# Router columns computed inside a half-empty weight block, with a new order of work on every engine

### What is the reference?

```python
shared = square(relu(x @ w_fc_sh)) @ w_proj_sh                 # 192 hidden columns
scores = sigmoid(x @ router_w.T)                               # 8 experts
idx    = top_k(scores + balance_bias, 2)
tw     = scores[idx] / (scores[idx].sum() + 1e-20)
combine = one_hot(idx) * tw
h      = square(relu(einsum('nc,ech->neh', x, w1)))            # 8 x 192 hidden columns
out    = shared + sum over experts of combine * (h @ w2)
```

### What was edited?

The router's 8 columns now sit in columns 64 to 71 of the half-empty block, and that block is made first: hidden piece m = 0 is the half-empty block, and the others move up by one (`block_of`). Rows 64 to 71 of its PSUM bank hold the logits by expert; ScalarE takes their exponential into `er` (8 rows x 392 tokens), and the piece `router` turns `er` to tokens by four matmuls against an 8x8 identity. VectorE reads the result from PSUM. Relu, square, weighting and the outward product take 64 rows for m = 0. The order of the pieces on TensorE, ScalarE and VectorE, and the list of bank turns, are all written anew.

```diff
-C_W1 = C_RT + 8
+C_W1 = C_RT
+        RT_ROWS = slice(64, 72)
...
             def router_exp(it):
-                bank, = B.wait(act, it, "f1_r")
-                nc.scalar.activation(lr[:, :, :], ps[0:HALF, bank, 0:NT * 8].rearrange("p (t e) -> p t e", e=8),
-                                     ACT.Exp, scale=-1.0).then_inc(m_exp.sem, 1)
+                bank, = B.wait(act, it, "f1_h0")
+                nc.scalar.activation(er[RT_ROWS, :], ps[RT_ROWS, bank, 0:TT], ACT.Exp, scale=-1.0
+                                     ).then_inc(m_exp.sem, 1)
...
             def router(it):                                   (VectorE)
-                dve.wait_ge(m_exp.sem, m_exp.at(it))
+                bank, = B.wait(dve, it, "f1_r")
-                step(nc.vector.tensor_scalar(score, score, 1.0, None, ALU.add))
+                step(nc.vector.tensor_scalar(score, ps[0:HALF, bank, 0:NT * 8].rearrange("p (t e) -> p t e", e=8), 1.0,
+                                             None, ALU.add))
...
             def router(it):                                   (TensorE)
+                pe.wait_ge(m_exp.sem, m_exp.at(it))
                 bank, = B.claim(pe, it, "f1_r")
-                pe.wait_ge(xl["f1"].sem, xl["f1"].at(it))
-                pe.wait_ge(w_f1_in, 48 * (STEPS - 1) if whole(it, STEPS - 1) else 48 * it + 48)
                 for t in range(NT):
-                    last = rows(ps[0:HALF, bank, 8 * t:8 * t + 8], t, "R", 0, 8, back)
+                    last = mm(ps[0:HALF, bank, 8 * t:8 * t + 8], er[RT_ROWS, tok(t)], ident[RT_ROWS, RT_ROWS], True, True)
+            def block_of(m):
+                return (m - 1) % MOE_M
...
-                B.fill(features(one(bank), "R", 8 + 128 * m, back, it, None), f"f1_h{m}")
+                B.fill(features(one(bank), "R", 128 * block_of(m), back, it, None), f"f1_h{m}")
```

More of the change, by code:

```diff
@@ L598, in layers @@
[L598 to L602, removed]
@@ new lines, in layers @@
+            f0("qk4", 5), f0("qk5", 7), a1("k1", 2), a1("r4", 3), a1("S101A", 4, 5), a1("S101B", 0, 1),
+            f0("qk6", 2), f0("qk7", 6), f0("qk8", 4), a1("mx0", 5), a1("q2", 3), f0("qk9", 7), a1("v0", 5),
+            a1("v1", 2), a1("S110A", 0, 1), a1("S110B", 4, 5), a1("r5", 6), f0("qk10", 2), a1("S111A", 4, 5),
+            a1("S111B", 0, 1), f0("qk11", 6), a1("k2", 4), a1("mx1", 5), f0("v0", 0), f0("var", 7),
+            a1("S200A", 4, 5), a1("S200B", 2, 3), a1("S201A", 0, 1), a1("S201B", 6, 7), f0("v1", 4),
@@ new lines, in layers @@
+            a1("S120A", 0, 1), a1("S120B", 2, 3), a1("pv0", 5), f0("v2", 4), a1("S121A", 0, 1), a1("S121B", 6, 7),
+            a1("dt0", 5), f0("v3", 4), a1("S210A", 0, 1), a1("S210B", 2, 3), a1("mx2", 6), f0("v4", 7),
+            a1("bc0", 5), a1("S211A", 0, 1), a1("S211B", 2, 3), f0("v5", 7), a1("S220A", 0, 1), a1("S220B", 4, 5),
+            a1("pv1", 6), f0("v6", 7), f0("rs0", 2, 3, 0, 1), a1("dt1", 5), f0("v7", 6), f0("rs1", 7, 0, 1, 2),
+            a1("bc1", 3), x_of("a0", 5, 6), f0("S100", 0, 1), f0("S101", 2, 3), f0("S110", 6, 7), a0("q0", 5),
@@ new lines, in layers @@
+            a0("S100A", 2, 3), a0("S100B", 0, 1), a0("S101A", 4, 5), a0("S101B", 6, 7), f0("pv2", 2),
+            x_of("f1", 3, 0), f0("S151", 4, 5), a0("mx0", 1), a0("v0", 2), f0("mx2", 6), f0("den0", 7),
+            f0("S230", 4, 5), f0("S231", 6, 7), a0("S110A", 0, 1), a0("S110B", 2, 3), f0("dt0", 4), f0("pv3", 5),
+            f0("S240", 0, 1), f1("h0", 6), f0("den1", 7), a0("S111A", 0, 1), a0("S111B", 2, 3), f0("S241", 4, 5),
+            f0("bc0", 6), f0("bc1", 7), f0("S250", 0, 1), a0("S200A", 2, 3), a0("S200B", 4, 5), f0("dt1", 6),
@@ new lines, in layers @@
+            a0("v1", 7), a0("S201A", 2, 3), a0("S201B", 0, 1), f0("S251", 4, 5), f0("pv4", 6), a0("S120A", 4, 5),
+            a0("S120B", 2, 3), a0("mx1", 7), a0("S121A", 0, 1), a0("S121B", 4, 5), f0("bc2", 2), f1("h1", 3),
+            a0("pv0", 6), f0("bc3", 7), a0("S210A", 4, 5), a0("S210B", 0, 1), f1("h2", 3), a0("S211A", 0, 1),
+            a0("S211B", 4, 5), a0("mx2", 7), f1("h3", 3), f1("r", 0), f1("h4", 7), f1("h5", 3), f1("h6", 4),
+            a0("pv1", 1), f0("pv5", 7), f0("den2", 3), f1("c", 7), a0("S220A", 0, 1), a0("S220B", 4, 5),
@@ new lines, in layers @@
+            f0("dt2", 3), f1("cb0", 7), f1("cb1", 0), f1("cb2", 1), f1("h7", 4), f0("bc4", 5), f1("cb3", 3),
+            f0("bc5", 7), f1("cb4", 0), f1("h8", 1), f1("h9", 3), a0("S221A", 0, 1), a0("S221B", 4, 5),
+            f1("cb5", 3), f0("out0", 2), f0("out1", 6), a0("dt0", 2), f1("cb6", 6), a0("pv2", 7), a0("bc0", 2),
+            a0("dt1", 0), f1("h10", 1), f1("cb7", 4), f1("cb8", 5), f1("h11", 6), a0("bc1", 7), f1("cb9", 1),
+            a0("dt2", 0), f1("h12", 6), f1("h13", 2), f1("cb10", 4), f1("cb11", 5), f1("cb12", 1), f1("cb13", 0),
@@ L849, in relu @@
                 bank, = B.wait(act, it, f"f1_h{m}")
-                nc.scalar.activation(hid[:, TILE[m], :], one(bank), ACT.Relu).then_inc(m_relu.sem, 1)
+                rows_ = slice(0, 64 if m == 0 else 128)
+                nc.scalar.activation(hid[rows_, TILE[m], :], ps[rows_, bank, 0:TT], ACT.Relu).then_inc(m_relu.sem, 1)
             def square(it, m):
@@ L891, in body @@
                 a_weights(b, "a1", 1, 1, 1)
-                a_outputs(b, "a1", 1)
                 a_weights(b, "a1", 2, 0, 0)
                 a_weights(b, "a1", 2, 0, 1)
+                a_outputs(b, "a1", 1)
+                affine_q(f, 0)
+                affine_q(f, 1)
+                turned(nxt, "a0")
+                affine_q(f, 2)
+                affine_q(f, 3)
+                queries_keys(nxt, "a0", 0)
                 minus_max(f, 0)
+                gate_exp(f)
+                f_weights(f, 0, 0)
+                affine_q(f, 4)
                 a_weights(b, "a1", 2, 1, 0)
                 a_weights(b, "a1", 2, 1, 1)
+                queries_keys(nxt, "a0", 1)
+                affine_q(f, 5)
                 a_outputs(b, "a1", 2)
[L899 to L903, removed]
                 f_weights(f, 0, 1)
-                turned(nxt, "a0")
-                gate_exp(f)
                 f_weights(f, 1, 0)
@@ L939, in body @@
                 square(b, 0)
+                denominators(f, 1)
+                f_weights(f, 4, 1)
+                f_weights(f, 5, 0)
+                a_weights(nxt, "a0", 0, 0, 0)
+                a_weights(nxt, "a0", 0, 0, 1)
+                a_weights(nxt, "a0", 0, 1, 0)
+                f_weights(f, 5, 1)
+                a_weights(nxt, "a0", 0, 1, 1)
+                f_outputs(f, 4)
                 relu(b, 1)
                 square(b, 1)
+                a_outputs(nxt, "a0", 0)
+                a_weights(nxt, "a0", 1, 0, 0)
+                a_weights(nxt, "a0", 1, 0, 1)
                 relu(b, 2)
                 square(b, 2)
-                a_weights(nxt, "a0", 1, 0, 0)
-                shares(b)
-                a_weights(nxt, "a0", 1, 0, 1)
+                a_weights(nxt, "a0", 1, 1, 0)
+                a_weights(nxt, "a0", 1, 1, 1)
                 relu(b, 3)
@@ L953, in body @@
                 relu(b, 6)
+                a_outputs(nxt, "a0", 1)
                 square(b, 6)
+                f_outputs(f, 5)
+                denominators(f, 2)
+                shares(b)
+                a_weights(nxt, "a0", 2, 0, 0)
+                a_weights(nxt, "a0", 2, 0, 1)
                 relu(b, 7)
@@ L1257, in weigh @@
                 dve.wait_ge(m_sq.sem, m_sq.at(it, m + 1))
-                tt(hid[:, TILE[m], :], hid[:, TILE[m], :], one(bank), ALU.mult).then_inc(m_u.sem, 1)
+                rows_ = slice(0, 64 if m == 0 else 128)
+                tt(hid[rows_, TILE[m], :], hid[rows_, TILE[m], :], ps[rows_, bank, 0:TT], ALU.mult).then_inc(m_u.sem, 1)
             def body(f, b, nxt):
@@ L1262, in body @@
                 rotated(b, 1)
-                measure(nxt, "a0")
                 rotated(b, 2)
                 rotated(b, 3)
-                square(f, 0)
+                measure(nxt, "a0")
                 a_largest(b, "a1", 0, 0, 0)
                 a_largest(b, "a1", 0, 0, 1)
-                rotated(b, 4)
-                rotated(b, 5)
+                square(f, 0)
+                square(f, 1)
+                square(f, 2)
+                square(f, 3)
+                square(f, 4)
                 scale(nxt, "a0")
@@ L1273, in body @@
                 a_largest(b, "a1", 0, 1, 1)
+                rotated(b, 4)
+                square(f, 5)
+                a_minus(b, "a1", 0)
+                square(f, 6)
+                square(f, 7)
+                square(f, 8)
                 a_values(b, "a1", 0)
-                square(f, 1)
+                square(f, 9)
+                a_values(b, "a1", 1)
                 a_largest(b, "a1", 1, 0, 0)
                 a_largest(b, "a1", 1, 0, 1)
-                square(f, 2)
-                square(f, 3)
-                square(f, 4)
-                square(f, 5)
-                a_minus(b, "a1", 0)
+                rotated(b, 5)
```

(257 more changed lines are left out.)

177 lines of the change are left out of this document (48 added, 129 removed).

### What does the profiler show before the change?

How to read it: one execution, slowest core, us unless ns; L and a number is a source line. 1 busy time by engine, 2 the same in 40 slices (tenths; PEclk the granted TensorE clock), 3 DMA queues, 4 the chain that set the end, 5 groups by cost and what they waited for, 6 DMA issues and landing times.

```text
span 6383.2 us, 148676 instructions
## 1 busy us (share of the span) xinstructions
PE 6044.3 (95%) x57354; PEld 5003.9 (78%) x57354; DVE 3704.3 (58%) x8625; ACT 2506.5 (39%) x4160; POOL 600.1 (9%) x969
## 2 busy tenths in 40 slices
PE   3968999999999999999999999999999999999998
PEld 3856887778888787888887788888778888887787
DVE  2536556666555666655566665555666655566653
ACT  2323344334334433443344344334434443344342
POOL 4230000000000000000000000000000000000000
PEclk9979999999999999999999999999999999999999
DMA  5510110111011101101110111011001101110110
GB/s 210 191 36 3 45 41 23 45 45 45 28 45 45 41 23 45 45 28 45 45 41 23 45 45 45 28 45 41 35 34 45 45 28 45 45 41 23 45 43 5
DMA packets 78829, 291.06 MB, mean 46 GB/s; under 512 B 9130, under 2 KB 35950, under 8 KB 65936
## 3 DMA queue, kind: packets, MB, share of 16 engines
q1 hardware_dynamic: 78096, 280.63, 11.9%
HBM read 255.00 MB, written 25.59 MB: 44 GB/s over the span
## 4 chain that ended last, share of the span: by engine, by line
PE 84%; issue 3%; ACT 2%; DVE 2%; DMA 2%; SPq 1%; POOL 0%; DVEq 0%; ACTq 0%; POOLq 0%
PE ps L1402 77%; PE ps L1463 2%; PE ps L1456 2%; DMA hin<-patch_tokens 2%; PE ps L1449 1%; ACT aprobs L778 1%; PE ps L1438 1%; PE ps L1442 1%; ACT L778 1%; ACT L798 1%; DVE work L1128 0%; SPq L674 0%; DVE bnst L1018 0%; DVE h L1005 0%; DVE aprobs L1049 0%
## 5 line engine op out<-in xcount | busy, mean ns | idle before, releaser
L1402 PE MATMUL ps<-wK,work 128*98 128x192 f32 x5120 | 870.7, 326 | 0.0
L1402 PEld LDWEIGHTS ps<-wK,work 128*98 128x98 f32 x5120 | 825.7, 165 | 11.2 <-issue 9.6
L1072 DVE TENSOR_REDUCE amx<-ps 98x4 f32<-98x784 f32 x768 | 712.5, 967 | 150.8 <-PE ps L1402 147.0
L778 ACT ACTIVATE aprobs<-ps 98x784 f32<-98x784 f32 x768 | 594.5, 824 | 464.8 <-PE ps L1402 460.0
L1402 PE MATMUL ps<-work 64*98 64x196 f32 x6144 | 648.7, 338 | 3.9 <-DVE fmx L1135 2.2
L1402 PEld LDWEIGHTS ps<-work 64*98 64x98 f32 x6144 | 461.7, 161 | 118.5 <-issue 104.0
L1135 DVE TENSOR_REDUCE fmx<-ps 98x4 f32<-98x784 f32 x384 | 365.1, 972 | 241.3 <-PE ps L1402 241.2
L824 ACT ACTIVATE fprobs<-ps 98x784 f32<-98x784 f32 x384 | 317.1, 826 | 422.8 <-PE ps L1402 420.0
L1402 PE MATMUL ps<-k,q 32*98 32x196 f32 x6144 | 394.3, 347 | 38.3 <-DVE aprobs L1049 27.2
L715 POOL TENSOR_TENSOR vareps<-bnmv,eps 98x2 f32<-98x2 f32 x256 | 50.7, 198 | 3755.6 <-DVE bnmv L1023 3755.6
L1402 PE MATMUL ps<-q,k 32*98 32x196 f32 x6144 | 379.2, 347 | 22.1 <-DVE work L1128 13.7
(11 more groups left out here) (203 smaller groups left out, 12385.8 us busy)
## 6 DMA issues: line engine op xcount, KB each, us to landing
px<-in_px SPq DMA_DIRECT2D x100, 384.0 KB, 3.0
rA<-f_weights SPq DMA_DIRECT2D x30, 1159.0 KB, 5.0
rAl<-f_weights SPq DMA_DIRECT2D x30, 1159.0 KB, 7.5
rB<-f_weights SPq DMA_DIRECT2D x30, 1159.0 KB, 11.2
rA<-f_weights SPq DMA_DIRECT2D x31, 900.0 KB, 4.5
rAl<-f_weights SPq DMA_DIRECT2D x31, 900.0 KB, 6.3
rB<-f_weights SPq DMA_DIRECT2D x31, 900.0 KB, 9.3
hin<-patch_tokens SPq DMA_DIRECT2D x64, 147.0 KB
```

The source lines that it names most:

```text
L778: nc.scalar.activation(aprobs[0:HALF, slot:slot + 2, :], two(bank), ACT.Exp, scale=float(D) ** -0.5 if s == "a0" else 16.0 ** -0.5).then_i ...
L1072: nc.vector.tensor_reduce(amx[:, both(im), g % 2, c:c + 33:32].rearrange("p x j -> p j x"), two(bank).rearrange("p j (x k) -> p j x k", x= ...
L1402: return nc.tensor.matmul(out_, lhs, rhs, start=first, stop=last, skip_group_check=True)
```

### How fast was the old version?

| what | before |
|---|---|
| median of 3 runs | 6392.53 us (6389.72 to 6393.08) |
| the profiled execution's own time | 6385.04 us |
| its span | 6383.2 us |
| TensorE matmul, busy | 6044.3 us, 95%, 57354 instructions |
| TensorE weight loads, busy | 5003.9 us, 78% |
| VectorE busy | 3704.3 us, 58% |
| ScalarE busy | 2506.5 us, 39% |
| GpSimd busy | 600.1 us, 9% |
| mean granted TensorE clock | 0.977 |
| chain that ended last, by engine | PE 84%, issue 3%, ACT 2%, DVE 2%, DMA 2% |

### What did the forecast say?

TensorE was taken to bound the kernel. From 6392.5 us, 35 us of router matmuls and 52 us of clock came off, giving about 6306 us; the stated forecast was 6312 us, range 6270 to 6385 us.

### Did it help?

About level: a run takes 0.47% less time than it did.

| what | after | before |
|---|---|---|
| median | 6361.31 us (6354.72 to 6368.49, 6 runs) | 6392.81 us (6389.72 to 6394.93, 6 runs) |
| ratio to before | 0.9953, 95% interval 0.9940 to 0.9965 | |
| the profiled execution's own time | 6362.25 us | 6385.04 us |
| its span | 6360.5 us | 6383.2 us |
| mean granted TensorE clock | 0.985 | 0.977 |

The kernel is faster by 31.5 us, 0.5%; about 81 us were forecast.

A forecast was written before the change was run, and what follows sets the result against it.

The forecast's parts named there:

- TensorE bounds the kernel: Where the change acts, TensorE is busy in 95% of the span, so work taken from it shortens the step nearly one for one.
- The router's own matmuls, 35 us: On TensorE, 20 router matmuls (1.8 us per step) go, four small ones (0.7 us) come: 35 us less over 32 steps.
- The clock, 52 us: Behind the router, the clock's fall to 1.2 GHz costs about 1.6 us per step; likely goes with the router's matmuls: 52 us.
- The half-empty block is computed either way: On TensorE, the block that takes in the router's columns is computed before and after; no cost was entered for it.
- The repeated waits I take as unchanged on balance: TensorE's largest repeated waits, 3.2 us per step before, stay the same, since both orders were written out piece by piece.
- the forecast's two gains: Per step on TensorE: the router's shorter matmuls, 35 us in all, and the clock no longer falling behind the router, 52 us.
- the chain from block 0 over ScalarE to the router: New chain from block 0 over ScalarE back to TensorE: several other pieces lie between its ends, so no wait was expected.

### Why was the prediction right in direction and wrong in size?

The main cause of the measured outcome: the router in the half-empty block is worth 54 us by itself (6336.9 us with the old order and full 128-row matmuls, beside 6391.3), the new order adds nothing to that (6336.3 us with both), and the part of the change that handles block 0 with 64 rows gives 25 us back (6361.3 us).

- **TensorE bounds the kernel: right.** It is busy 95% of the span before and after, and with the new order 33 us of matmuls taken from it shorten the time by 34 us.
- **The router's own matmuls, 35 us: right in the new order.** The forecast took 1.82 us off each step and put 0.7 us back. The new piece takes 0.78 us, and with the new order and 128 rows the old router costs 6370.4 us against 6336.3, 34 us. With the old order little of it is left, as told at the end of this part.
- **The clock, 52 us: right in size partly by luck, half right in cause.** In the 31 steps between the first and the last matmul of f0's variance the time at the lower level went from 164 us to 48 us, so at most 58 us came back there; outside them it grew from 135 to 150 us. The forecast laid the fall on the router's 8-column matmuls alone. Taking the router away in the old order did end the falls behind it; but the new order with the old router, a dense piece ahead of it, has none behind it either. In these kernels the fall came only where the narrow router stood behind that long stretch of attention pieces; that the dense piece ahead is what keeps the clock up is likely, not shown. The forecast also read only one kind of fall. Of 40 between 900 and 6100 us, 26 stood behind the router and 13 behind an attention stretch some 86 us earlier in the step, shown below; the order takes both kinds away (six falls remain, of a third kind, each right behind the longest wait of TensorE in its step, 1.7 to 1.8 us), the router the first kind alone. In the 31 steps the lower level lasts 41 us with the order alone, 72 us with the router alone and 48 us with both (all with 128 rows): the two parts take away the same loss and do not add.

The second kind of fall, TensorE's windows before (window, its length, busy, granted clock, DMA), with the fall behind the router in another step ahead of it:

```profile
3297.30:3301.10 3.80, 3.80 (x56) 1.00 0.02 4
3301.10:3304.50 3.40, 3.40 (x12) 0.50 0.01 2
3392.00:3400.10 8.10, 6.71 (x79) 1.00 0.01 2
3400.10:3403.50 3.40, 3.40 (x35) 0.50 0.00 0
```

Ahead of the second there is a wait (6.71 of 8.10 us busy), ahead of the first none. The Trainium skill ("TensorE: Matmul & The Clock Gate", the table of the two states in Part 1) puts the lower level down to an idle engine; the first fall came while the profile has TensorE busy without a gap, so here the kind of work counted as well.

- **"The half-empty block is computed either way": the step that failed first.** The forecast put its cost at nothing. The hidden columns are computed as before; the outward product is not: the change runs block 0 through it with 64 rows of the array between blocks of 128. The same count of passes then takes 0.70 us longer per step, and with 128 rows the changed kernel takes 6336.3 us instead of 6361.3. The rows left out save nothing: a pass starts 162 ns after the one before at 64 rows and at 128, and the whole loss sits at the changes, 0.17 us each. The Trainium skill ("TensorEngine Tiling", Key Properties) says that changing the tiling mode drains the engine; the trace fits that, with 0.35 us for going in and out once, though no row shows the drain itself.
- **"The repeated waits I take as unchanged on balance": true of the waits, and still the other step that failed.** Waits of TensorE from 900 to 6100 us are 115.6 us before (5200 less 5084.4 busy) and 105.4 after. But an order costs more than its waits. With the old router and 128 rows the new order, alone, has the clock at the lower level for 103 us less and shortens the span by only 16.5 us (6383.2 to 6366.7); with half of the 103 us as the gain, an estimate, it is 35 us slower at the full clock. One part of that lies outside the 31 steps: the rest of the span is 23.7 us longer, 10 us of which is clock by the same estimate. The other lies in the steps: TensorE's pieces take 1.2 us per step more at the full clock, with 102 changes of shape (matmuls that take another number of array rows or columns than the one before) per step for 98. Taking six changes out by swaps cut 0.8 us of TensorE per step, but brought waits and only 7 us in all, so how much of the order's price is changes of shape stays open.

In the profiled spans, from kernel to kernel: the order alone takes off 16.5 us (52 us of clock off, 35 us of its own price on), the new router on top of it 30.9 us, and the 64 rows put 24.7 us on, 22.7 us in all; the medians differ by 31.5 us. The forecast had the router and the clock and neither the price of the order nor that of the 64 rows. What each part is worth depends on which comes first: taken first, with the old order and 128 rows, the router takes off 47.3 us, and the order on top of it nothing.

For the router alone falls short of the 87 us of the forecast's two gains as well. By the same estimate it gains 48 us of clock and hardly anything at the full clock (6233.7 us before, 6234.1 with it), though its matmuls are 33 us shorter. Its trace shows a wait that the added pieces brought: TensorE waits 10.5 us in 29 steps for VectorE's reading of the logits, because the router's bank goes next to an output projection. (The forecast expected no wait from the chain from block 0 over ScalarE to the router, and no such wait is listed with either order; this one lies behind the router.) It also has two changes of shape per step more, which at 0.13 to 0.17 us each would be 8 to 11 us, an estimate. The rest stays open.

### What carries over to other kernels?

When a block is only partly filled, see whether cutting the matmuls to the rows that count saves anything. Here it saved nothing, since passes followed each other at the same 162 ns with 64 rows and with 128, and it cost a change of the array's shape on either side: compute the zero rows. Judge a new order by its whole price: the waits, the changes of shape on the engine that bounds, and the filling and draining of the pipeline, which here gave back half or more of what the steady steps gained. Two parts of a change that take away the same loss (here the same falls of the clock) do not add; try each alone.

### What did the runs show of the hardware?

The granted clock fell to its lower level, 1.2 GHz, without a gap in TensorE's busy time, behind 20 matmuls of 8 moving columns and one attention piece that followed some 9 us of attention matmuls and small transposes; the same 20 matmuls in another order, behind a dense piece of 128-row matmuls, brought no fall. At the lower level the same matmuls started 0.33 us apart instead of 0.18 us. A short excursion from 128-row to 64-row matmuls and back cost 0.35 us, all of it at the two changes: between them a pass of 192 columns started 162 ns after the one before, as with 128 rows.
